# Moving VectorE's statistics, moments and reciprocal to other steps of an attention batch

## What was changed

In VectorE's program the statistics of batch b+3 move from behind the row maximum of step 0 to behind that of step 1, its moments from step 1 to step 7, and the reciprocal for batch b-1 from step 12 to step 9. No instruction is added, removed or resized, and no semaphore changes.

```diff
             for i in range(STEPS):
                 if live(b + 1):
                     row_max(b + 1, i)
-                if i == 0 and live(b + 3):
+                if i == 1 and live(b + 3):
                     norm_stats(b + 3)
-                if i == 1 and live(b + 3):
+                if i == 7 and live(b + 3):
                     norm_moments(b + 3)
                 if i == 0 and b == B - 1:
                     ffn["first_stats"](dve)
                     ffn["first_rows"](dve)
-                if i == 12 and live(b - 1):
+                if i == 9 and live(b - 1):
                     invert(b - 1)
```

## What the kernel has to compute

```python
def _layernorm(x, axis=-1, eps=1e-05):
    m = jnp.mean(x, axis=axis, keepdims=True)
    v = jnp.var(x, axis=axis, keepdims=True)
    return (x - m) / jnp.sqrt(v + eps)

def _L0_xcond_ref(q, k, v, k_length):
    b, hd, lq = q.shape
    lk = k.shape[-1]
    d = hd // NUM_HEADS
    qh = q.reshape(b, NUM_HEADS, d, lq)
    kh = k.reshape(b, NUM_HEADS, d, lk)
    vh = v.reshape(b, NUM_HEADS, d, lk)
    s = SCALE * jnp.log(k_length.astype(jnp.float32))[:, None, None, None]
    attn = jnp.einsum('bhdq,bhdk->bhqk', qh, kh)
    attn = jax.nn.softmax(s * attn, axis=-1)
    out = jnp.einsum('bhqk,bhdk->bhdq', attn, vh)
    return out.reshape(b, hd, lq)

x = x + _L0_xcond_ref(_layernorm(x, axis=-1), ctx_2048, ctx_2048, itok_B_779_1933)
```

## Where the time went without the edit

| what | value |
|---|---|
| median of 3 runs | 1292.62 us (1290.73 to 1296.33) |
| profiled execution | 1294.89 us, span 1293.0 us |
| TensorE busy | 1154.8 us (89%) |
| VectorE busy | 896.2 us (69%) |
| ScalarE busy | 901.3 us (70%) |
| GpSimd busy | 853.7 us (66%) |
| span 350 to 560 us: TensorE, VectorE, ScalarE, GpSimd busy | 195.59, 191.41, 182.97, 190.29 of 210 us |
| row maxima on VectorE | 512, mean 1213 ns |
| exponentials on ScalarE | 512, mean 1023 ns |

### One profiled run, no edit

How to read it: one execution, slowest core, us unless ns; L and a number is a source line. 1 busy time by engine, 2 the same in 40 slices (tenths; PEclk the granted TensorE clock), 3 DMA queues, 4 the chain that set the end, 5 groups by cost and what they waited for, 6 DMA issues and landing times.

```text
span 1293.0 us, 26974 instructions
## 1 busy us (share of the span) xinstructions
PE 1154.8 (89%) x9154; PEld 454.7 (35%) x9154; DVE 896.2 (69%) x1418; ACT 901.3 (70%) x1324; POOL 853.7 (66%) x1114
## 2 busy tenths in 40 slices
PE   2888899999999989999999876888899999999995
PEld 0222222232322222223223232344345555555553
DVE  6987799899989989999999654776633333333331
ACT  1686798899989878888888942655345556655663
POOL 6455566885699899999992327868625555555553
PEclk9998899999999999999999988989989999999998
DMA  4388755464646455556554599983126666666664
GB/s 132 96 240 243 216 164 161 132 189 146 181 123 194 129 170 149 171 158 190 148 172 122 156 248 178 164 147 96 60 90 112 117 115 115 117 112 118 124 118 69
DMA packets 163148, 190.11 MB, mean 147 GB/s; under 512 B 63742, under 2 KB 97534, under 8 KB 163016
## 3 DMA queue, kind: packets, MB, share of 16 engines
q1 hardware_dynamic: 142248, 146.46, 42.3%
q0 software_dynamic: 18592, 37.73, 16.4%
q10 hardware_dynamic: 2176, 4.19, 1.3%
HBM read 109.15 MB, written 70.24 MB: 139 GB/s over the span
## 4 chain that ended last, share of the span: by engine, by line
PE 53%; DMA 12%; POOL 11%; issue 7%; ACT 6%; DVE 5%; SPq 5%; POOLq 0%; ACTq 0%; DVEq 0%
PE o_ps L765 15%; PE f_gu_ps L1907 10%; PE score_ps L727 7%; PE score_ps L746 7%; PE f_down_ps L1926 5%; DMA out_dram<-f_x,ids_all 4%; ACT probs L644 3%; DVE neg_max L573 2%; POOL list_dram L1301 2%; ACT o_sb L651 2%; SPq L263 2%; PE f_gu_ps L1818 1%; PE f_down_ps L1838 1%; DMA o_dram<-o_sb 1%; POOL list_dram L1291 1%
## 5 line engine op out<-in xcount | busy, mean ns | idle before, releaser
L573 DVE TENSOR_REDUCE neg_max<-score_ps 128x2 f32<-128x1024 f32 x512 | 606.7, 1213 | 66.7 <-PE score_ps L727 62.4
L644 ACT ACTIVATE probs<-score_ps 128x1024 f32<-128x1024 f32 x512 | 522.2, 1023 | 96.9 <-PE score_ps L746 90.0
L765 PE MATMUL o_ps<-probs,v_t 128*32 128x256 f32 x4096 | 333.1, 397 | 18.2 <-ACT o_sb L651 16.5
L727 PE MATMUL score_ps<-stack 48*128 48x512 f16 x1024 | 205.3, 398 | 44.0 <-DMA stack<-split_dram 28.7
L746 PE MATMUL score_ps<-stack 50*128 50x512 f16 x1024 | 202.9, 393 | 5.8 <-DMA stack<-nm_rows 4.1
L1365 POOL DMA_INDIRECT out_dram<-f_x,ids_all x71 | 112.5, 1584 | 135.2 <-ACT f_x L1734 58.9
L1591 DVE SCALAR_TENSOR_TENSOR f_hid<-f_gu_ps,up_scale_all,f_gate 128x256 f32<-128x256 f32 x71 | 34.3, 483 | 208.6 <-ACT f_gate L1725 208.6
L1907 PE MATMUL f_gu_ps<-gate_up,f_xt 128*128 x636 | 146.7, 380 | 0.0
L765 PEld LDWEIGHTS o_ps<-probs,v_t 128*32 128x32 f32 x4096 | 82.8, 108 | 158.7 <-issue 150.5
L746 PEld LDWEIGHTS score_ps<-stack 50*128 50x128 f16 x1024 | 49.2, 93 | 204.5 <-issue 111.6
L1926 PE MATMUL f_down_ps<-f_down,f_hid_t 128*128 x426 | 103.4, 379 | 0.0
(11 more groups left out here) (269 smaller groups left out, 1609.9 us busy)
## 6 DMA issues: line engine op xcount, KB each, us to landing
stack<-split_dram SPq DMA_DIRECT2D x384, 64.0 KB, 2.3
split_dram<-split_sb SPq DMA_DIRECT2D x64, 256.0 KB, 3.6
o_dram<-o_sb SPq DMA_DIRECT2D x128, 128.0 KB, 4.0
x_in<-in_x_dram SPq DMA_DIRECT2D x32, 256.0 KB, 3.6
ctx_sb<-in_ctx_dram SPq DMA_DIRECT2D x32, 256.0 KB, 4.0
gate_up<-in_L_ffn_gate_up_w_dram SPq DMA_DIRECT2D x8, 1024.0 KB, 6.8
num<-o_dram SPq DMA_DIRECT2D x32, 256.0 KB
x_again<-in_x_dram SPq DMA_DIRECT2D x32, 256.0 KB
```

The costliest lines, as they stand in the source:

```text
L573: nc.vector.tensor_reduce(neg_max[:, t % 2, pair // 2, :, column_of:column_of + 1], score_ps[:, (2 * n) % SCORE_RING], AX.X, ALU.max, nega ...
L644: nc.scalar.activation(probs[:, n % PROBS_RING], score_ps[:, slot], ACT.Exp, scale=1.0 / SCORE_SCALE)\
L727: last = nc.tensor.matmul(score_ps[:, (2 * n) % SCORE_RING, half], stack[rows, t % 2, 0, pair, g * P:(g + 1) * P], stack[rows, t % 2, 1, p ...
L765: last = nc.tensor.matmul(o_ps[row:row + SLOT, cols], v_t[:, t % 2, g, 2 * pair + half, :], probs[:, n % PROBS_RING, half, q * L // 2:(q + ...
```

## A guess before measuring

VectorE and TensorE were taken as both nearly full, 20.8 us a batch. To 1293 us came 142 us for 24 regular batches, 6 for the last and 4 for the first six: 1445 us, range 1420 to 1468.

## Timing with the edit

The edit cost 16.3% of the run time.

The changed kernel takes 1508.45 us (1501.88 to 1510.89, 6 runs) against 1294.51 us before (1290.73 to 1301.52, 6 runs): a ratio of 1.1629, 95% interval [1.1603, 1.1654]. It is slower by 214 us, where 1445 us was forecast.

A forecast was written before the change was run, and what follows sets the result against it.

The forecast's parts named there:

- The wait: At step 10 TensorE stands still for GpSimd's split of the row maxima, from 529.9 to 535.6: 5.7 us per batch.
- TensorE's other turn: The turn of the other half's maxima, 10.2 us after the first, waits for GpSimd: another 0.2 us.
- the price of a regular batch: In the attention stage each of 24 regular batches gets 5.9 us longer, 142 us in all.
- the first batches: The first six batches already take about 28 us each and hide part of the stall: 4 us there.
- What comes back: Earlier reciprocal and better alignment with ScalarE's copies return at most VectorE's idle 0.9 us, which TensorE's stall swallows.
- The strongest way to the other side: GpSimd's wait for the moments is absorbed, TensorE's turn doesn't wait, alignment gives 0.5 us in 24 batches: 1281 us; faster 0.03.

## Afterwards

### Why the prediction was wrong in size: the wait came as forecast, the clock behind it was left out

- **The cause of the loss.** The late moments hold GpSimd's fixed order, and TensorE, in program order itself, waits for the end of it. With the moments alone moved to step 7 the kernel took 1503.94 us, with the other two moves alone 1299.99 us, against 1508.45 us for all three and 1294.51 us before. TensorE's wait for the split maxima grew from 7.7 to 160.0 us. The page "PSUM — Partial Sum Buffer" of the Trainium skill says in "Engine vs sequencer instructions" that the queues of ScalarE, VectorE and GpSimd are strictly first in, first out, and that TensorE's products start and end in program order; for TensorE the trace agrees, as nothing overtook the waiting turn (one product group at 620.87 us, the next row at 626.93).
- **The wait: as forecast.** The forecast read from the trace of before that GpSimd needs 9.7 us from the moments to the end of the split of the maxima, and that TensorE turns them 2.1 us later, and made a stall of 5.7 us. The rows after show 9.7 us and stalls of 5.4 us. With the moments at step 4 instead of 7 the slack gave a stall of 1.5 us, and 1.42 us was measured. The forecast added 0.2 us at TensorE's other turn; in the changed kernel the slowed TensorE came to that turn 11.9 us after the first and didn't wait, and kept busy during the stall it came after 10.5 us and waited 0.21.
- **The step that failed: the price of a regular batch, without the clock.** The forecast of 5.9 us had TensorE go on at full speed behind the stall. It went on at 0.50 of the clock for 4.7 us. In the 22 batches from 9 to 31 a batch became 7.5 us longer: TensorE's idle time grew by 5.3 us, and its busy time by 2.25 us for the same products, as the granted clock was 0.85 there instead of 0.99. Kept busy by products of no use during the stall, it went on at 1.00, and a batch took 27.74 us instead of 29.25. That gives back 1.5 of the 2.25 us, since these products and the waits that were left took 6.1 us per batch at the turns (5.05 and 1.05) where the waits alone had taken 5.7. Nothing in the forecast asked what some 5 us of idle time do to the clock.
- **The term that was mis-sized: the first batches.** The forecast said that the first six batches already take about 28 us each and so hide most of the stall, 4 us in all. The rows of before don't show that: from batch 2 to batch 8 they have 139.6 us, 23.3 each. After, the same six take 168.5 us, 28.8 more. Over the seven to batch 9, which lose 36.1 us, TensorE's waits for the split maxima grew from 1.2 to 30.2 us and its busy time by 11.7, and only 2.3 us of its waits for the stack's loads went away (10.9 to 8.6).
- **The whole sum.** Forecast were 4 us for six batches, 142 for 24 regular ones at 5.9 and 6 for the last, 152 in all, with one batch too many, as 30 batches have late moments. The profiled executions differ by 206.9 us: 36.1 in seven batches, 165.8 in 22, and 5.0 at the last one. The largest part that was left out is the slower work behind the stalls, 49.6 us in the 22 batches; the first six add 25 us to the error, and the stall itself was forecast slightly too long (5.9 us for 5.3).
- **What comes back: nothing, as forecast.** The reciprocal and the statistics beside ScalarE's copies had at most 0.9 us per batch to give. With those two moves alone the ratio was 1.0029 [1.0004, 1.0054], and the reciprocal at step 9 waited 11.5 us for its denominators over the whole span, where it had waited 5.5 before.
- **The strongest way to the other side,** that the wait for the moments could be absorbed and leave 1281 us, was not reached by any order that was tried. With the splits of maxima ahead of the preparation in GpSimd's program and the stack's and the maxima's loads ahead of the split's write in SyncE's, late moments cost little in three successive batches without weight conversions (65.5 us together, 64.2 before, 86.3 in the changed kernel), and the kernel took 1465.32 us, as TensorE then waited for the other half's maxima in the batches with conversions (5.84 us in the one looked at). With the stack's load left behind the split's write, the kernel took 1514.51 us, as the same late preparation then held that load (TensorE waited 204.2 us for it).

### What to carry to other kernels

The place of an instruction of 0.16 us can be worth 200 us: ask not what it takes, but what stands behind it in the programs of the engines that wait for it, and when the busiest engine wants the last of that. The slack is one subtraction on the timeline (here 529.88, the turn, less 527.76, the end of the split), and delay beyond it was paid in almost every batch. To a stall of TensorE add the slow stretch behind it, and take the number and length of the batches from the starts of one row that each of them has. Moving the urgent work ahead in one queue isn't enough where a second queue has the same order: here the wait went from TensorE's turns to its stack.

### What the runs showed of the hardware

- A TensorE that was idle for 5.4 us once a batch worked behind the stall that was looked at for 4.7 us at a granted clock of 0.50 (eight products that took 0.64 us together took 1.08), and 30 products of an identity in the idle time, 5.05 us of work for nothing, kept it at 1.00 and made the kernel 31.5 us faster (1508.45 to 1476.93, one run).
- Over 22 batches with such stalls the granted clock was 0.85 instead of 0.99, and TensorE was busy for 499.69 us instead of 450.09 with the same products.
- With a stall of 1.42 us once a batch the clock fell too, 2 us after TensorE had gone on: at 618.87 a pair of scores took 0.39 us, at 621.88 it took 0.61, and at 624.09 0.38 again. Over 22 batches it was 0.95.
